# Kernel matrices, load order and expert blocks rearranged in a fused Sinkhorn, attention and mixture-of-experts kernel

### What is the reference?

```python
# Sinkhorn on each of 8 matrices of 128 x 128 (x), r = fside_BxS_0, c = cond_1024
K = exp(-M / 0.1);  K = K / max(K.sum(), EPS)
for _ in range(31):                       # each with a test whether u still moves
    v = c / max(K^T u, EPS)
    u = r / max(K v, EPS)
P = u * K * v^T
x = x + attention(P)                      # 16 heads of 8, 128 tokens per batch
h = modulated_product(x, cond_1024)       # 128 x 128 weights, scaled per batch
xf = layernorm(h, ln_w, ln_b)
logits = xf @ router_w                    # 8 experts, each token goes to the best one
routed = sum_e silu((xf*w_e) @ gate_e) * ((xf*w_e) @ up_e) @ down_e
shared = silu(xf @ sh_gate) * (xf @ sh_up) @ sh_down
out = x + h + routed + shared
```

### What does the change do?

x is loaded in two halves, one on SP's queue and one on ACT's, and xT is gone: TensorE transposes the exponentials of kr into PSUM, and ACT scales them from there into kcT. The row sums are two reductions of DVE in place of ACT's accumulation; ACT scales half of kr; all splits into parts are DVE's, and POOL makes none. The square roots of the last two batches are taken one batch at a time, and one product of the expert choice is put later. POOL adds two of the last four batches of y_sb ahead of its scatters. SP reads four start rows, loads these blocks, then reads eleven more, ahead of the two stores and the other loads. In the expert blocks TensorE's order in a step becomes rows, gate, transposes of hmid, up, down, the down product stands one step earlier, and DVE in place of ACT takes hmidT out of PSUM. Of the base sums only the first is ahead of the first rowsT. The diff, without declarations of semaphores and of arguments:

```diff
@@ -314,9 +315,7 @@
         def _(sp):
-            for half in range(2):
-                bs = slice(HB * half, HB * half + HB)
-                sp.dma_start(x_sb[:, bs, :], x[bs].rearrange("b n m -> n b m")).then_inc(x_in[half], 16)
+            sp.dma_start(x_sb[:, 0:HB, :], x[0:HB].rearrange("b n m -> n b m")).then_inc(x_in[0], 16)
             for t, s in ((r_sb, r), (c_sb, c), (cols, bias_cols), (modT_sb, modT)):
@@ -336,14 +335,15 @@
             sp.wait_ge(starts_ready, 1)
-            _, start_of = nc.values_load_multi_w_load_instructions(
-                row_start[0:1, :], engines=[mybir.EngineType.SP], min_val=0, max_val=P * (REGIONS - 1),
-                skip_runtime_bounds_check_because="an expert skips at most its region, and the blocks passed are few")
-            sp.wait_ge(slots_filled, 16 * (E + 1))
-            sp.wait_ge(rows_stored, 16 * B)
-
-            def load(j):
-                sp.dma_start(block_rows[:, j, :], slot_rows[bass.ds(start_of[j], P), :]).then_inc(rows_in[j], 16)
+            def starts(j0, j1):
+
+                _, values = nc.values_load_multi_w_load_instructions(
+                    row_start[0:1, j0:j1], engines=[mybir.EngineType.SP], min_val=0, max_val=P * (REGIONS - 1),
+                    skip_runtime_bounds_check_because="an expert skips at most its region, and the blocks passed are few")
+                return values
+
+            def load(j, start):
+                sp.dma_start(block_rows[:, j, :], slot_rows[bass.ds(start, P), :]).then_inc(rows_in[j], 16)
 
@@ -351,12 +351,16 @@
 
+            early = starts(0, 4)
+            sp.wait_ge(slots_filled, 16 * (E + 1))
+            sp.wait_ge(rows_stored, 16 * B)
             for j in range(4):
-                load(j)
+                load(j, early[j])
+            late = starts(4, BLOCKS)
             store(0)
...
             for j in range(4, BLOCKS):
-                load(j)
+                load(j, late[j - 4])
             sp.wait_ge(out_filled, 16 * 3)
@@ -405,9 +409,6 @@
 
-
-            pool.wait_ge(kcT_scaled, B)
-            g.tensor_tensor(kcT[:, 1], kcT[:, 0], upper(kcT[:, 0]), ALU.subtract).then_inc(kcT_split, 1)
 
@@ -512,11 +513,13 @@
                             ).then_inc(row_step, 1)
+            rest(4)
+            rest(5)
             pool.wait_ge(slots_filled, 16 * (E + 1))
...
                 scatter_rows(grp)
-            for b in range(HB, B):
-                rest(b)
+            rest(6)
+            rest(LAST)
 
@@ -527,22 +530,19 @@
         def _(act):
-            act.dma_start(xT_sb[:], xT.rearrange("b m n -> m b n")).then_inc(xt_in, 16)
+            act.dma_start(x_sb[:, HB:B, :], x[HB:B].rearrange("b n m -> n b m")).then_inc(x_in[1], 16)
 
...
                 act.wait_ge(x_in[b // HB], 16)
-                nc.scalar.activation(kr[:, 0, b, :], x_sb[:, b, :], ACT.Exp, scale=-1.0 / MU,
-                                     accum_out=rowsum[:, b:b + 1]).then_inc(exp_done, 1)
+                nc.scalar.activation(kr[:, 0, b, :], x_sb[:, b, :], ACT.Exp, scale=-1.0 / MU).then_inc(exp_done, 1)
+
+            act.wait_ge(kT_mm, B)
+            act.wait_ge(cs_ready, 2)
+            for b in range(HB, B):
+                nc.scalar.activation(kr[:, 0, b, :], kr[:, 0, b, :], ACT.Copy, scale=rs[:, b:b + 1]).then_inc(kr_scaled, 1)
             for b in range(B):
-                act.wait_ge(xt_in, 16)
-                nc.scalar.activation(kcT[:, 0, b, :], xT_sb[:, b, :], ACT.Exp, scale=-1.0 / MU).then_inc(exp_done, 1)
-
-
-            act.wait_ge(cs_ready, 1)
-            for b in range(B):
-                act.wait_ge(exp_done, B + b + 1)
-                nc.scalar.activation(kcT[:, 0, b, :], kcT[:, 0, b, :], ACT.Copy, scale=cs[:, b:b + 1]
-                                     ).then_inc(kcT_scaled, 1)
+                nc.scalar.activation(kcT[:, 0, b, :], bank[6 + b // HB][:, P * (b % HB):P * (b % HB) + P], ACT.Copy,
+                                     scale=cs[:, b:b + 1]).then_inc(kcT_scaled, 1)
             act.wait_ge(norm_in, 1)
@@ -613,11 +613,10 @@
 
-            def root(grp):
-
-                b0, b1 = GROUPS[grp]
-                act.wait_ge(var_ready, grp)
-                nc.scalar.activation(rstd[:, b0:b1], var_eps[:, b0:b1], ACT.Sqrt).then_inc(root_done, 1)
+            def root(b):
+
+                act.wait_ge(var_ready, b - 4)
+                nc.scalar.activation(rstd[:, b:b + 1], var_eps[:, b:b + 1], ACT.Sqrt).then_inc(root_done, 1)
 
@@ -640,8 +639,9 @@
             features(1, bank[4])
+            root(6)
             h_copy(7)
-            root(2)
+            root(7)
             nc.scalar.activation(table_probe[:], ident[:, 0:1], ACT.Silu)
@@ -650,7 +650,7 @@
 
-            for s in range(BLOCKS + 2):
+            for s in range(BLOCKS + 1):
                 j = s
@@ -658,24 +658,22 @@
                                          scale=block_rows[:, j, P:P + 1]).then_inc(silu_done, 1)
-                j = s - 2
+                j = s - 1
                 if j >= 0:
...
                     nc.scalar.copy(block_out[:, j, :], bank[7][:, 0:P]).then_inc(block_out_ready, 1)
-                j = s - 1
-                if 0 <= j < BLOCKS:
-                    act.wait_ge(hmidT_mm, j + 1)
-                    if j >= 2:
-                        act.wait_ge(down_mm, j - 1)
-                    nc.scalar.activation(hmidT[:, j % 2], bank[6][:, 0:FC * P], ACT.Copy).then_inc(hmidT_ready, 1)
 
...
             pe.wait_ge(const_made, 3)
-            pe.wait_ge(exp_done, B)
-            mm(bank[0][:, 0:B], ones[:], rowsum[:], start=True, stop=True).then_inc(total_mm, 1)
+            for b in range(B):
+                pe.wait_ge(exp_done, b + 1)
+                nc.tensor.transpose(bank[6 + b // HB][:, P * (b % HB):P * (b % HB) + P], kr[:, 0, b, :], ident[:]
+                                    ).then_inc(kT_mm, 1)
+            pe.wait_ge(rows_summed, 2)
+            mm(bank[1][:, 0:B], ones[:], rowsum[:], start=True, stop=True).then_inc(total_mm, 1)
 
@@ -892,6 +890,7 @@
             known_ranks(1, rank_of[1])
+            pe.wait_ge(hit_ready, 2)
             norm_transposes(2, bank[5])
@@ -925,7 +924,7 @@
 
-            for s in range(BLOCKS + 3):
+            for s in range(BLOCKS + 2):
                 j = s
@@ -941,12 +940,8 @@
                        start=True, stop=True).then_inc(gate_mm, 1)
-                    if j >= 2:
-                        pe.wait_ge(hmid_ready, j - 1)
-                    mm(bank[4 + j % 2][:, 0:FF], rowsT[:, j % 2], gu_sb[:, bass.ds(expert_of[j], 1), FF:2 * FF],
-                       start=True, stop=True).then_inc(up_mm, 1)
                 j = s - 2
-                if 0 <= j < BLOCKS:
+                if j >= 0:
                     pe.wait_ge(hmid_ready, j + 1)
@@ -956,7 +951,13 @@
                     last.then_inc(hmidT_mm, 1)
-                j = s - 3
+                j = s - 1
+                if 0 <= j < BLOCKS:
+                    if j >= 2:
+                        pe.wait_ge(hmid_ready, j - 1)
+                    mm(bank[4 + j % 2][:, 0:FF], rowsT[:, j % 2], gu_sb[:, bass.ds(expert_of[j], 1), FF:2 * FF],
+                       start=True, stop=True).then_inc(up_mm, 1)
+                j = s - 2
                 if j >= 0:
@@ -977,24 +978,11 @@
 
-            dve.wait_ge(small_in, 16 * N_SMALL)
             v.memset(kept[:, 0, :], 0.0)
...
             done(v.memset(inv[:, 1, 1:PARTS, :], 0.0))
-
-            dve.wait_ge(total_mm, 1)
-            done(v.tensor_scalar(total[:], bank[0][:, 0:B], EPS, None, ALU.max))
-            done(v.reciprocal(inv_total[:], total[:]))
-            v.tensor_tensor(cs[:], c_sb[:], inv_total[:], ALU.mult).then_inc(cs_ready, 1)
-            done(v.tensor_tensor(rs[:], r_sb[:], inv_total[:], ALU.mult))
-            for b in range(B):
-                last = v.tensor_scalar(kr[:, 0, b, :], kr[:, 0, b, :], rs[:, b:b + 1], None, ALU.mult)
-            done(last)
-            done(v.tensor_tensor(kr[:, 1], kr[:, 0], upper(kr[:, 0]), ALU.subtract))
-            v.tensor_tensor(kr[:, 2], kr[:, 1], upper(kr[:, 1]), ALU.subtract).then_inc(kernels_made, 1)
-
             done(v.memset(floor[:], LOWEST))
@@ -1003,11 +991,31 @@
 
+            for half in range(2):
+                bs = slice(HB * half, HB * half + HB)
+                dve.wait_ge(exp_done, HB * half + HB)
+                v.tensor_reduce(rowsum[:, bs], kr[:, 0, bs, :], AX.X, ALU.add).then_inc(rows_summed, 1)
+
+            dve.wait_ge(total_mm, 1)
+            done(v.tensor_scalar(total[:], bank[1][:, 0:B], EPS, None, ALU.max))
+            done(v.reciprocal(inv_total[:], total[:]))
+            dve.wait_ge(small_in, 16 * N_SMALL)
+            v.tensor_tensor(rs[:], r_sb[:], inv_total[:], ALU.mult).then_inc(cs_ready, 1)
+            v.tensor_tensor(cs[:], c_sb[:], inv_total[:], ALU.mult).then_inc(cs_ready, 1)
+            dve.wait_ge(cs_ready, 1)
+            dve.wait_ge(kT_mm, B)
+            for b in range(HB):
```

(97 more changed lines are left out.)

### What does the profiler show before the change?

How to read it: one execution, slowest core, us unless ns; L and a number is a source line. 1 busy time by engine, 2 the same in 40 slices (tenths; PEclk the granted TensorE clock), 3 DMA queues, 4 the chain that set the end, 5 groups by cost and what they waited for, 6 DMA issues and landing times.

```text
span 227.7 us, 7266 instructions
## 1 busy us (share of the span) xinstructions
PE 163.6 (72%) x2339; PEld 129.5 (57%) x2339; DVE 154.9 (68%) x542; ACT 103.2 (45%) x288; POOL 135.3 (59%) x291
## 2 busy tenths in 40 slices
PE   0214666666666666667989999999999996999920
PEld 0114555555555555556646667666767675888820
DVE  0396666666666666666588999999988585654400
ACT  3752000000000000012989999999995620566520
POOL 7254333333333333338848879999995680388884
PEclk9999999999999999999999999999999999999995
DMA  6992214399993000000000000000000115644442
GB/s 176 238 419 84 36 35 35 87 196 186 181 162 45 0 0 0 0 0 1 3 0 3 0 3 0 3 0 4 1 0 3 47 47 139 124 43 40 38 38 29
DMA packets 20639, 13.93 MB, mean 61 GB/s; under 512 B 1552, under 2 KB 20240, under 8 KB 20368
## 3 DMA queue, kind: packets, MB, share of 16 engines
q1 hardware_dynamic: 17168, 11.71, 24.8%
q0 software_dynamic: 2416, 1.52, 5.6%
q10 hardware_dynamic: 1040, 0.52, 0.8%
HBM read 6.98 MB, written 7.75 MB: 65 GB/s over the span
## 4 chain that ended last, share of the span: by engine, by line
PE 38%; issue 28%; POOL 18%; DVE 5%; POOLq 4%; DMA 2%; ACT 1%; SPq 1%; DVEq 0%; ACTq 0%
PE bank L728 12%; PE bank L739 6%; POOL out_dram L524 5%; POOL u_now L414 3%; POOL u_diff L418 3%; POOL u_diff L416 3%; PE bank L754 3%; POOL u_prev L423 3%; PE bank L942 2%; DMA modT_sb<-modT_dram 2%; PE bank L946 2%; PE bank L965 2%; PE bank L704 2%; POOLq L412 2%; PE bank L833 1%
## 5 line engine op out<-in xcount | busy, mean ns | idle before, releaser
L689 PE MATMUL bank<-inv,kr 128*128 128x1 bf16 (+1 forms) x744 | 24.9, 167 | 22.6 <-DVE inv L1022 16.7
L484 POOL TENSOR_TENSOR probsT<-probsT 128x512 f16<-128x512 f32 x32 | 37.1, 1162 | 6.6 <-ACT probsT L309 6.4
L557 ACT ACTIVATE moved_each<-bank 128x8 f32<-128x8 f32 x31 | 5.5, 178 | 76.2 <-PE bank L698 76.2
L689 PEld LDWEIGHTS bank<-inv,kr 128*128 128x128 bf16 x744 | 22.2, 104 | 25.2 <-DVE inv L1022 19.2
L309 ACT ACTIVATE probsT<-bank 128x512 f16<-128x512 f32 x64 | 34.8, 610 | 0.0
L728 PE MATMUL bank<-kT_head,qT_group 128*128 128x512 f32 x64 | 33.6, 610 | 0.7 <-DVE shifted L1068 0.7
L414 POOL TENSOR_TENSOR u_now<-r_sb,inv 128x8 f32<-128x8 f32 x31 | 7.2, 231 | 41.5 <-DVE inv L1022 39.7
L524 POOL DMA_INDIRECT out_dram<-block_out,block_rows x15 | 23.3, 1556 | 13.4 <-ACT block_out L664 9.8
L739 PEld LDWEIGHTS bank<-ident,probs 128*128 128x128 f32 x128 | 15.8, 141 | 16.5 <-issue 10.7
L689 PE MATMUL bank<-inv,kcT 128*128 128x1 bf16 (+1 forms) x744 | 24.2, 165 | 0.0
L1017 DVE TENSOR_TENSOR_SCAN sums<-bank,floor 128x32 f32<-128x32 f32 x62 | 13.8, 223 | 15.2 <-PE bank L689 15.2
(11 more groups left out here) (185 smaller groups left out, 346.1 us busy)
## 6 DMA issues: line engine op xcount, KB each, us to landing
slot_rows_dram<-block_rows SPq DMA_DIRECT2D x8, 520.0 KB, 13.1
gu_sb<-gate_up_dram SPq DMA_DIRECT2D x1, 2304.0 KB, 10.0
down_sb<-down_dram SPq DMA_DIRECT2D x1, 1152.0 KB, 12.2
block_rows<-slot_rows_dram SPq DMA_DIRECT2D x15, 65.0 KB, 2.0
out_dram<-zero_row_dram SPq DMA_DIRECT2D x1, 960.0 KB, 38.0
x_sb<-x_dram SPq DMA_DIRECT2D x2, 256.0 KB, 4.9
xT_sb<-xT_dram ACTq DMA_DIRECT2D x1, 512.0 KB, 5.3
out_dram<-y_sb SPq DMA_DIRECT2D x2, 256.0 KB, 2.4
```

The lines of the kernel that those rows point to most:

```text
L484: g.tensor_tensor(probsT16[:, t % RING, 1], probsT[:, t % RING], probsT16[:, t % RING, 0], ALU.subtract).then_inc(split_done, 1)
L689: last = mm(out[:, COLS * b:COLS * b + PARTS - k], upper(matrix[:, k, b, :]), upper(inv[:, side, 0:PARTS - k, b:b + 1]).rearrange("p k b - ...
```

### What were the times without the change?

| What | Value |
| --- | --- |
| time, median of 3 runs | 230.66 us (229.92 to 231.15) |
| the profiled execution: its time, its span | 229.9 us, 227.7 us |
| PE busy (share of the span) | 163.6 us (72%) |
| DVE busy | 154.9 us (68%) |
| POOL busy | 135.3 us (59%) |
| ACT busy | 103.2 us (45%) |
| chain that ended last | PE 38%, issue 28%, POOL 18%, DVE 5% |
| PE busy in 0 to 10 and 10 to 20 us | 0.71 us and 2.13 us |
| PE, POOL busy in 190 to 228 us | 26.84 us, 23.34 us |

### What did the forecast say?

Another engine was taken to set the pace in each of three places, at the end the first block's output and POOL's 1.86 us scatters. Start 2.2, middle 0.3 and end 1.0 sum to 3.5 us: 230.66 becomes 227.1 us, range 225.0 to 229.2.

### Did it help?

About level: a run takes 0.39% less time than it did.

| | before | after |
| --- | --- | --- |
| median of 19 runs | 230.30 us | 229.29 us |
| ratio, 95% interval | | 0.9961 (0.9948 to 0.9975) |
| span of the profiled execution | 227.7 us | 226.6 us |

A forecast was written before the change was run, and what follows sets the result against it.

The forecast's parts named there:

- the start: Before the 31 rounds: first scan near 15.2 in place of 17.39, a gain of 2.2 us, the rounds unchanged.
- the routing: Middle: half of POOL's last y_sb additions ahead of the scatters, and the roots apart, give 0.3 us.
- the first scatter: End: POOL's first scatter into the output comes 1.3 us earlier.
- the distance between the scatters: End: waiting for the hmidT copy adds 0.2 to 0.3 us to TensorE's 1.67 us step; some 0.3 us go back.
- the end part: Expert blocks and POOL's fifteen scatters: first scatter earlier, some of it given back by TensorE's longer step; net 1.0 us.
- The rival in the forecast: Expert blocks: TensorE's step 2.25 us, copy uncovered; fourteen steps cost 5.5 us against 3.8 gained, 232.4 us; slower, chance 0.05.

### Why the forecast fell short

The measured gain is 1.0 us (230.30 to 229.29 us, ratio 0.9961, 0.9948 to 0.9975), where 3.5 us had been forecast, with 225.0 to 229.2 us as the range. In the two traces the last scatter comes 0.9 us earlier. Against the forecast the start gave 0.4 us more, the routing 0.2 less, the first scatter 0.9 less, and the distance between the scatters cost 1.9 us more.

**Main cause of the outcome.** The new order of the expert blocks made TensorE's step 2.07 us, where it was 1.67, and that is above the 1.86 us that POOL needs for each of its fifteen scatters into the output. The scatters then followed the blocks, 2.01 us apart, which over fourteen distances costs 14 x 0.15 = 2.1 us. With the old expert loop put back into the changed kernel, the scatters were 1.86 us apart again and the kernel took 227.1 us (0.9897 of the kernel before on that chip, 0.9852 to 0.9942); with the new expert loop and the parted base sums alone in the kernel before, they were 2.01 us apart and the kernel took 231.45 us (1.0063, 1.0033 to 1.0093).

**The start: right, its size a little low.** The forecast was that the Sinkhorn loop would begin 2.2 us earlier, since x comes sooner, the second exponentials are gone, and all splits of the kernel matrices are DVE's and none waits for POOL. The first scan came at 14.75 in place of 17.39, 2.64 us earlier; DVE began to scale at 8.42, where 8.9 had been put down, which is the difference. With the new start alone the kernel took 227.64 us, 2.4 us under the kernel before on that chip.

**The routing: its effect is there, its gain isn't.** The forecast gave 0.3 us for moving half of POOL's additions ahead of its row scatters and for taking the last square roots apart. DVE's last step of the routing (expert_index) fell from 1.24 to 0.40 us, which is the effect meant. But TensorE then waited 1.15 us for the rows of the first block: the loads wait until the last row scatter has landed. From the moment the start rows of the blocks are known to the first gate product it took 6.13 us before and 6.20 after. So what was gained there, by the routing and by moving the second base sum (0.69 us of DVE) behind the transposed rows of the first block, did not arrive at the end. With the new expert loop and the parted base sums alone, this stretch was 5.68 us; there the landing took at most 2.76 us, 3.78 in the changed kernel, so the base sum's part could be seen. Up to the start rows the trace shows 0.07 us, which is less than the up to 1 us by which equal code differs between traces. Reading four start rows ahead of the other eleven lay behind the same landing: with all fifteen read together, the kernel took 229.57 us (0.9977, 0.9960 to 0.9994), no different from the change within the intervals.

**The first scatter: direction right, its size too large.** It was to gain 1.3 us in the end part: 0.69 of it is the base sum that the first block's transposed rows no longer wait for, and the rest, 0.6, was to come from the shorter pipeline. From first gate to first scatter the time fell from 5.06 to 4.61 us, 0.45; the base sum's part went into the wait for the rows, so that 0.4 us were left.

**The distance between scatters: the step that failed.** The forecast said that DVE's copy of hmidT would show by 0.2 to 0.3 us in TensorE's step, that the step would be about 1.9 us, "just above POOL's pace", and that some 0.3 us would go back. The step became 2.07 us and 2.2 us went back between the first scatter and the last. The copy and its hand-offs take 0.59 us, and the up product covers 0.43 of them, which leaves 0.16, even less than was put down. What was left out is the down product itself: hmidT is its weights, so with the copy in the same step the first weight load has nothing to hide under, and the product takes 0.71 us of the chain and not 0.44. With the down product alone one step later, the copy still DVE's and the order otherwise new, it was 0.44 again, the step 1.64 us and the scatters 1.86 us apart. 0.16 + 0.27 = 0.43 us on a step of 1.64 make the 2.07. The second fault is one of arithmetic: the kernel had only 0.19 us of slack per block (1.86 - 1.67), and what exceeds a slack is paid fourteen times. By the forecast's own 0.2 to 0.3 us that is 0.1 to 1.5 us, not 0.3.

**The rival in the forecast**, a step of 2.25 us because the copy isn't covered, and 232.4 us in all, had the right kind of loss, a TensorE step above POOL's pace that is paid fourteen times. Its reason was right in part only: the copy was mostly covered, and the larger share of the longer step is the weight load. It got a chance of 0.05; the kernel did not become slower, but 2.2 us of its 5.5 came.

### What carries over to other kernels?

Where one engine hands out results at a fixed pitch, write down the slack of every other engine per round, and multiply each change of a round by the number of rounds; a gain at the first round comes once. Before a matmul is put right behind the copy that makes its weights, add what the product takes longer when its weight load can no longer hide (0.27 us here) to the wait. A piece that looks good within a change, such as the start here with 2.4 us, is worth timing alone: it can pay for a loss in another piece that nobody then sees.

### What did the runs show of the hardware?

**An instruction fetch goes with a late landing.** In the kernel after a packet of the queue "instruction" (7 packets with 0.11 MB in all, so about 16 KB each) falls at 184.2 us, 1.7 us after the last indirect scatter of rows began, and that scatter lands after 3.78 us. With 120 more waits among TensorE's instructions the fetch fell at 182.9 us, 0.2 us after the begin, and the landing took 2.92 us. In the four other kernels in which a fetch fell 1.6 to 1.8 us after that begin (old loop put back, down product later, new start alone, all start rows read together) the landing took 3.75 to 3.96 us; in the kernel before and in the one with the new loop alone none fell there, and the load was issued 2.75 and 2.76 us after the scatter began. Each is one profiled execution. Which wait of the DMA engines the fetch lengthens was not looked into. The Trainium skill, "Runtime: NRT & Kernel Launch", section "Instruction fetch mechanics", states that instructions are fetched by DMA in blocks of 16 KiB and calls the cost of crossing such a boundary mostly hidden; the size agrees with the 0.02 MB of the row, but here the landing was 0.86 us longer with the fetch beside it (3.78 and 2.92 us). So adding instructions to one engine can move the landing of another's DMA.

**Equal parts differ between executions.** From the first scan to the row starts the code of the kernel before and that of the one with the new start alone are the same, yet it took 168.52 us in the one and 169.50 in the other; in five kernels with the new routing it took 168.45 to 169.24. A single trace doesn't settle a difference under 1 us across that stretch; the distance between the scatters was 1.86 us in all four kernels with the down product a step later, and 2.01 to 2.02 in all four with it in the step of its transposes.
